# Attention kernel: row sums as a tiled product with ones, inverses spread through DRAM, GpSimd normalising one head later, turned inputs over three banks

## The diff under test

- The row sums become two matmuls with a 128x64 block of ones, one for each half of the columns, into the two partition halves of `ps_max[1]`. Each sum then stands on 64 partitions. They now come before the turning of the maxima and wait for the maxima's reduction instead of for ScalarE's copy of them.
- The turning of widened inverses is gone. ScalarE copies the sums to SBUF (`inv_cols`, under the name `sums`) and `ps_o` unnormalised to `oT`. Two DMAs take one row of each half to a 32x32 square, VectorE inverts it, one DMA writes it to DRAM, and two DMAs read it back, spread over 64 partitions each.
- GpSimd multiplies `oT` by the inverses, at the head after the next; VectorE no longer does so.
- The first q and k products of a head come before the first row product, which now waits for the copy of the sums.
- The turned tiles of the next batch's input use three banks and four `xhat` buffers instead of one bank and two buffers; six of the eight are turned at place 6 and two at place 7, and the order around them is rewritten.
- The last head divides out of `ps_max[1]` directly.

```diff
-                def sum_rows(b, h, rows_kept):
-                    pe.wait_ge(max_row_done, rows_kept)
+                def sum_rows(b, h, all_max):
+                    pe.wait_ge(neg_max_done, all_max)
                     pe.wait_ge(acc_done, 56 * b + 7 * h + 7)
-                    for m in range(4):
-                        for half in range(2):
-                            r = 4 * half + m
-                            ins = pe.matmul(ps_max[0][:, 2 * m + half:2 * m + half + 1], acc[:, r * P:(r + 1) * P],
-                                            ones[:, :], start=True, stop=True)
+                    for half in range(2):
+                        ins = pe.matmul(ps_max[1][half * DH:(half + 1) * DH, :], ones[:, :],
+                                        acc[:, half * HALF:(half + 1) * HALF], start=True, stop=True)
                     ins.then_inc(sum_done, 1)
-                def spread_inv(b, h):
...
+                def begin_head(b, h):
+                    if h >= 1:
+                        p_at_v(b, h - 1, 4)
+                        sum_rows(b, h - 1, 8 * b + h + 1)
+                    turn_max(b, h)
+                def plain_head(b, h, last):
+                    begin_head(b, h)
+                    free_of_qk(b, h + 1, 0)
+                    project_qk(b, h + 1, 1, 0, 4)
+                    rows(b, h + 1, 0, 1)
+                    project_qk(b, h + 1, 1, 4, 8)
+                    rows(b, h + 1, 1, 2)
+                    project_qk(b, h + 1, 1, 8, 12)
+                    rows(b, h + 1, 2, 3)
+                    scores(b, h, 0, 1)
+                    rows(b, h + 1, 3, 4)
+                    scores(b, h, 1, 3)
...
+                        if j == 0:
...
+                            if h >= 2:
+                                pe.wait_ge(sum_copied, 8 * b + h - 1)
...
+                def store_o(b, h):                      # ScalarE
+                    act.wait_ge(sum_done, 8 * b + h + 1)
+                    if h >= 1:
+                        act.wait_ge(o_done, 8 * b + h)
+                    act.activation(sums[:, :], ps_max[1][:, :], ACT.Copy).then_inc(sum_copied, 1)
+                    act.wait_ge(pv_done, 8 * b + h + 1)
+                    act.wait_ge(oT_free[h % 2], 128 * b + 16 + 32 * (h // 2))
+                    act.activation(oT[h % 2][:, :], ps_o[:, :], ACT.Copy).then_inc(o_copied, 1)
...
+                def square_sums(b, h):                  # DMA queue
+                    sp.wait_ge(sum_copied, 8 * b + h + 1)
+                    for half in range(2):
+                        sp.dma_start(sums_sq[16 * half:16 * half + 16, :],
+                                     sums[DH * half:DH * half + 1, :].rearrange("o (r n) -> o r n", r=16)).then_inc(sums_in, 16)
+                def spread_inv(b, h):
+                    sp.wait_ge(recip_done, 8 * b + h + 1)
+                    sp.dma_start(inv_scratch[h % 2].rearrange("a (r n) -> (a r) n", r=16), inv_sq[:, :]).then_inc(inv_out, 16)
+                    sp.wait_ge(inv_out, 128 * b + 16 * h + 16)
+                    for half in range(2):
+                        sp.dma_start(inv_cols[DH * half:DH * half + DH, :],
+                                     inv_scratch[h % 2][half:half + 1, :].broadcast_to([DH, HALF])).then_inc(inv_in, 16)
...
+                def normalise_o(b, h):                  # GpSimd, called as (b, h - 2) before add_probs(b, h, 1)
+                    pool.wait_ge(o_copied, 8 * b + h + 1)
+                    pool.wait_ge(inv_in, 256 * b + 32 * h + 32)
+                    pool.tensor_tensor(oT[h % 2][:, :], oT[h % 2][:, :], inv_cols[:, :], ALU.mult).then_inc(o_done, 1)
...
+        def turn_bank(t):
+            bank = ps_misc if t in (4, 5, 6) else ps_max[1] if t in (1, 3) else ps_max[0]
+            return bank[:, :].rearrange("p (k n) -> p k n", k=KC)
...
+                def turning_head(b, h):                 # TensorE, place 6
+                    begin_head(b, h)
+                    free_of_qk(b, h + 1, 0)
+                    project_qk(b, h + 1, 1, 0, 4)
+                    pe.wait_ge(max_row_done, 8 * b + h + 1)
+                    turn_xhat(b + 1, 0, turn_bank(0))
+                    project_qk(b, h + 1, 1, 4, 8)
+                    pe.wait_ge(sum_copied, 8 * b + h)
+                    turn_xhat(b + 1, 1, turn_bank(1))
+                    project_qk(b, h + 1, 1, 8, 12)
+                    free_of_xhat(b + 1, 0)
+                    turn_xhat(b + 1, 2, turn_bank(2))
+                    scores(b, h, 0, 1)
+                    free_of_xhat(b + 1, 1)
+                    turn_xhat(b + 1, 3, turn_bank(3))
+                    scores(b, h, 1, 3)
+                    free_of_xhat(b + 1, 3)
+                    rows(b, h + 1, 0, 2)
```

More of the change, by code:

```diff
@@ L31 @@
 V_ROWS = [1, 4, 7, 10]
[L32 to L33 removed]
+XHATS = 4
 EPS = 1e-5
@@ L211, in store_o, with head @@
                                      oT[h % 2][half * DH:(half + 1) * DH, :]).then_inc(oT_free[h % 2], 16)
[L213 to L231, removed]
+                def head(b, h, last):
+                    if h == 2 and not last:
+                        sp.wait_ge(xhat_done, 8 * b + 8)
+                        for i in range(4):
+                            load_x(b + 1, i)
+                    if h == 5 and last:
+                        sp.wait_ge(xhat_done, 8 * B)
+                        for i in range(2):
+                            sp.wait_ge(oT_free[i], 16 + 128)
+                        sp.dma_start(stage[:, 0], chunks_of(o_scratch)[0]).then_inc(pass2_in, 16)
+                        sp.dma_start(stage[:, 1], w_r.rearrange("(k p) n -> p k n", p=P)).then_inc(pass2_in, 16)
+                    if has_next(b, h, 1, last):
+                        copy_qk(b, h + 1, 0)
+                    place_max_row(b, h)
+                    if h >= 1:
+                        square_sums(b, h - 1)
+                    if h >= 2:
+                        store_o(b, h - 2)
+                    if has_next(b, h, 1, last):
+                        copy_qk(b, h + 1, 1)
+                    if h >= 1:
+                        spread_inv(b, h - 1)
@@ L233, in _ @@
                 copy_qk(0, 0, 0)
                 copy_qk(0, 0, 1)
-                copy_qk(0, 1, 0)
-                place_max_row(0, 0)
-                copy_qk(0, 1, 1)
+                head(0, 0, False)
+                head(0, 1, False)
                 with sp.Fori(0, B - 1) as b:
-                    heads(b, False)
-                heads(B - 1, True)
-                store_o(B - 1, HEADS - 1)
+                    for h in range(2, HEADS + 2):
+                        head(b, h, False)
+                for h in range(2, HEADS):
+                    head(B - 1, h, True)
@@ L284, in _, with head @@
                 pool.tensor_tensor(wv_lo[:, :, :], wv_raw, f32(wv_hi[:, :, :]), ALU.subtract).then_inc(wv_lo_done, 1)
[L286 to L294, removed]
-                with pool.Fori(0, B - 1) as b:
-                    heads(b, False)
-                heads(B - 1, True)
+                def head(b, h, last):
+                    if h >= 2:
+                        normalise_o(b, h - 2)
+                    if h == 5 and not last:
+                        rstd_of(b + 1)
+                    for j in range(1, TT):
+                        add_probs(b, h, j)
+                head(0, 0, False)
+                head(0, 1, False)
+                with pool.Fori(0, B - 1) as b:
+                    for h in range(2, HEADS + 2):
+                        head(b, h, False)
+                for h in range(2, HEADS):
+                    head(B - 1, h, True)
+                normalise_o(B - 1, HEADS - 2)
             @block.vector
@@ L348, in store_v, with reduce_max @@
                     dve.tensor_tensor(v[:, t, :], v_bank(b, t), bv[:, :], ALU.add).then_inc(v_stored, 1)
[L350 to L355, removed]
+                def reduce_max(b, h, first, end):
+                    for j in range(first, end):
+                        r, kh = rows_of(j)
+                        dve.wait_ge(rows_done, 128 * b + 16 * h + j + 1)
+                        dve.tensor_reduce(half_max[:, r, kh:kh + 1], ps_max[(j + 1) % 2][:, :], AX_X,
+                                          ALU.max).then_inc(max_done, 1)
                 def join_max(b, h):
@@ L389, in _ @@
                 for half in range(2):
[L390 to L395, removed]
+                    store_qk_lo(0, 0, half, (ps_misc, ps_o)[half])
+                for t in range(4):
+                    reduce_max(0, 0, 3 * t, 3 * t + 3)
+                    store_v(0, t)
+                reduce_max(0, 0, 12, 16)
                 join_max(0, 0)
-                def head(b, h, last, first=False):
+                def plain_head(b, h, last):
                     place = h % HEADS
-                    bx = b + 1
-                    bv_ = b + h // HEADS
-                    more = has_next(b, h, 1, last)
                     extra = not last
@@ L405, in head @@
```

(294 more changed lines are left out.)

384 lines of the change are left out of this document (96 added, 288 removed).

## The computation

```python
qk = x @ W_qk + b_qk                                   # x is layer-normed before
qk = qk.reshape(b, s, H, D_HEAD, 2); q, k = qk[..., 0], qk[..., 1]
v = (x @ W_v + b_v).reshape(b, s, H, D_HEAD)
sim = jnp.einsum('bihd,bjhd->bhij', q, k) * scale
attn = jax.nn.softmax(sim, axis=-1)
o = jnp.einsum('bhij,bjhd->bihd', attn, v).reshape(b, s, V_DIM)
y = _layernorm(o @ W_out + b_out, ln_gamma, ln_beta)
```

## Where the time went without the edit

| | before |
|---|---|
| median of three (lowest to highest) | 2963.3 us (2961.91 to 2963.69) |
| the profiled execution | 2955.59 us, span 2953.8 us |
| PE busy | 2775.7 us (94%) |
| DVE busy | 1795.2 us (61%) |
| POOL busy | 1342.6 us (45%) |
| ACT busy | 1223.7 us (41%) |
| granted TensorE clock, mean | 0.972 |

### Profiler output for the unedited kernel

The page is one execution under the profiler, slowest core; times in us unless marked ns, Lnnn a source line. Parts: engine busy times, 40 slices in busy tenths (PEclk is TensorE's granted clock), DMA queues, the critical chain, the costliest instruction groups (busy, mean ns, idle before and its releaser), DMA issues. The chain is left out here.

```text
span 2953.8 us, 37679 instructions
## 1 busy us (share of the span) xinstructions
PE 2775.7 (94%) x12400; PEld 1947.1 (66%) x12400; DVE 1795.2 (61%) x2888; ACT 1223.7 (41%) x1657; POOL 1342.6 (45%) x675
## 2 busy tenths in 40 slices
PE   5999999999999999999999999999959999999999
PEld 4666666566666656666665666666547777777777
DVE  5555455545645554664555456455368888888885
ACT  2334243334423432442343244233445655565554
POOL 2565355445535644563555365356613233332332
PEclk9999999999999999999999999999969999999999
DMA  3110111021111101111110111011031212111120
GB/s 100 54 26 22 52 29 26 18 55 29 26 47 27 29 22 52 31 24 50 23 33 22 48 29 29 15 29 54 22 100 58 71 57 71 60 67 67 61 71 29
DMA packets 72641, 128.39 MB, mean 43 GB/s; under 512 B 11024, under 2 KB 11536, under 8 KB 72464
## 3 DMA queue, kind: packets, MB, share of 16 engines
q1 hardware_dynamic: 72464, 126.14, 15.2%
HBM read 58.73 MB, written 33.55 MB: 31 GB/s over the span
## 5 line engine op out<-in xcount | busy, mean ns | idle before, releaser
L272 POOL TENSOR_TENSOR acc<-acc,probs 128x1024 f32<-128x1024 f32 x384 | 914.6, 2382 | 238.3 <-ACT probs L501 210.5
L354 DVE TENSOR_REDUCE half_max<-ps_max 128x1 f32<-128x512 f32 x1024 | 684.1, 687 | 524.8 <-PE ps_max L606 511.9
L501 ACT ACTIVATE probs<-ps_st 128x1024 f32<-128x1024 f32 x512 | 522.0, 1023 | 652.0 <-PE ps_st L626 633.0
L268 POOL TENSOR_TENSOR acc<-probs 128x1024 f32<-128x1024 f32 x64 | 152.9, 2389 | 786.9 <-ACT probs L501 786.9
L635 PE MATMUL ps_o<-probs,v 128*64 128x512 f32 x2048 | 468.5, 599 | 6.1 <-issue 6.1
L606 PE MATMUL ps_max<-kA,qA 128*128 128x512 f32 x1024 | 409.5, 428 | 30.8 <-DVE half_max L354 15.9
L625 PE MATMUL ps_st<-qA,kA 128*128 128x512 f32 x1024 | 424.3, 414 | 0.3 <-ACT probs L501 0.3
L626 PE MATMUL ps_st<-qB,kB 65*128 65x512 f32 x1024 | 412.7, 403 | 0.0
L635 PEld LDWEIGHTS ps_o<-probs,v 128*64 128x64 f32 x2048 | 136.1, 137 | 271.1 <-issue 240.2
L606 PEld LDWEIGHTS ps_max<-kA,qA 128*128 128x128 f32 x1024 | 194.4, 194 | 149.9 <-DVE half_max L354 49.5
L484 ACT ACTIVATE kA<-ps_misc,bqk 64x512 fp32r<-64x512 f32 x127 | 86.6, 682 | 430.1 <-PE ps_misc L569 427.3
(11 more groups left out here) (166 smaller groups left out, 4548.2 us busy)
## 6 DMA issues: line engine op xcount, KB each, us to landing
stage<-in_L_attn_x_dram SPq DMA_DIRECT2D x32, 512.0 KB, 5.8
qA<-qA SPq DMA_DIRECT2D x128, 128.0 KB, 2.2
kB<-kA SPq DMA_DIRECT2D x128, 128.0 KB, 2.3
o_scratch<-oT SPq DMA_DIRECT2D x128, 128.0 KB, 2.3
stage<-o_scratch SPq DMA_DIRECT2D x16, 1024.0 KB, 5.6
xc<-in_L_attn_x_dram SPq DMA_DIRECT2D x16, 1024.0 KB, 5.2
out_dram<-gate SPq DMA_DIRECT2D x64, 256.0 KB, 2.0
probs<-in_L_attn_W_qk_dram SPq DMA_DIRECT2D x4, 512.0 KB, 9.8
```

The costliest lines, as they stand in the source:

```text
L268: pool.tensor_tensor(acc[:, :], probs[:, 0, :], probs[:, 1, :], ALU.add).then_inc(acc_done, 1)
L272: pool.tensor_tensor(acc[:, :], acc[:, :], probs[:, j, :], ALU.add).then_inc(acc_done, 1)
L354: dve.tensor_reduce(half_max[:, r, kh:kh + 1], ps_max[(j + 1) % 2][:, :], AX_X, ALU.max).then_inc(max_done, 1)
L501: act.activation(probs[:, j, :], ps_st[j % 2][:, :], ACT.Exp).then_inc(exp_done, 1)
```

## A guess before measuring

TensorE, busy for 94% of the span, was taken to set the pace of the attention pass. Savings of 104 us at the head boundaries and 15 us from three banks led to a forecast of 2848 us, between 2815 and 2895.

## Timing with the edit

The kernel now needs 3.7% less time.

The changed kernel took 2854.6 us (median of four, 2849.87 to 2859.82) beside 2963.5 us for the kernel before on the same chip: a ratio of 0.9631, 95% interval 0.961 to 0.9653. That is 109 us less; 2848 us was forecast.

The account below looks back on a forecast made before the run.

Parts of the forecast that it names:

- TensorE sets the pace: Attention pass: TensorE busy 94% of the span, so what leaves its stream leaves the time unless another engine takes over.
- The size a head: Head boundary: net saving of about 1.65 us a head.
- sums and turning of the maxima: Head boundary: two new matmuls 0.91 us plus turning about 0.15, so 1.05 instead of 2.51 us.
- the wait of the first row product for the copied sums: Head boundary: new wait for ScalarE's copy, mostly covered by four q and k products; 0.25 us left for it.
- the turning of the inverses: TensorE's stream: this turning goes, saving 0.36 us a head.
- the 0.1 that was to be saved behind it: Behind the turning of the inverses: a slow start of about 0.1 us goes as well.
- The size over all heads: Head boundaries: about 1.65 us a head makes 104 us over 63 heads.
- No other engine took over: Head boundary: sums hardly wait for GpSimd; its added multiplication, about 1.2 us, fits its idle time; DMAs have a whole head.
- The feared chain: Head boundary: late GpSimd delays ScalarE's copy; 2.5 us a head against 1.65 saved gives 3015 us; slower overall 0.05.
- The three banks: Turning of the next batch's input: waits such as 0.77 us for VectorE go, perhaps 2 us a batch, 15 us in all.
- the boundary's term: Head boundaries: 104 us saved over 63 heads.

## Afterwards

### Why the prediction was right

The kernel went from 2963.5 to 2854.6 us; 2848 us had been forecast, from 104 us at the head boundaries and 15 us at the turning of the next batch's input. (These two add up to 119 us, which would give 2844.) In what follows a head is the time from one of ScalarE's copies of the row maxima to the next, and its place is its number in the batch, 0 to 7; at places 6 and 7 the next batch's input is turned, and a plain head is one at places 2 to 5.

**Main cause: TensorE's stream at the boundary between two heads became shorter, and TensorE sets the pace.** Eight matmuls with one output column each (1.94 us), a wait for ScalarE (0.43) and a turning of inverses (0.36) gave way to one pair of tiled matmuls of 0.95 us. A plain head went from 27.62 to 25.97 us. That TensorE's stream is what counts was tried by issuing the pair of sums a second time: each plain head grew by 0.86 us, the slot of the second pair, and the kernel took 2900.2 us. With the turning of the inputs put back and only the new sums, inverses and boundary kept, the kernel took 2832.5 us: this part alone carries more than the whole gain.

**The size a head: right.** 1.65 us was forecast, 1.65 measured for an undisturbed head. The terms: sums and turning of the maxima 0.98 us (1.05 forecast), the wait of the first row product for the copied sums 0.17 (0.25 forecast), the turning of the inverses 0.36 as forecast; the 0.1 that was to be saved behind it is taken up by other shifts as small.

**The size over all heads: too small.** Over the attention heads this part gave 120 us (from 2052.4 to 1932.4 us between the first and the last copy of the maxima), not 104. What is over goes at least in part with TensorE's clock. Before, some heads took 29.2 instead of 27.6 us, at a granted clock of 0.94 against 1.00 in their neighbours (places 1 and 5 of the second batch among them); after the change places 2 to 4 have none such. My estimate from the granted clock of every head (one less the clock, times the head's length) is that the lower level cost at most 56 us of attention before and at most 20 with the turning put back. Against this, TensorE's waits for instructions at the edge of the loop over batches grew from 6.1 to 13.8 us, and at place 7 the first row product waits 1.3 us a batch for the copied sums. Why the clock fell less often was not tried.

**No other engine took over at the boundary of a plain head: right.** The feared chain was that ScalarE's copy of the sums waits for GpSimd's multiplication behind its last addition. The trace after has GpSimd done at 460.44 and the copy beginning at 461.31. The sums' way through DRAM lands in 1.7, 1.3 and 2.8 us, in a head of 26 us, and GpSimd's multiplication is not found waiting for it.

**The three banks: wrong, in sign.** They were to save 2 us a batch, 15 us in all, by taking away waits for the one bank. As the change was made, the rewritten turning (three banks, four buffers, a new order, normalisations moved to place 5) cost time: with the turning put back as it was, the kernel took 2832.5 us, 22 us less than with the whole change. Two things were left out of this term, and they pull against each other.

- The rewritten turning saved more than forecast where the inputs are turned. At the last two places of a batch the heads went from 30.37 and 47.39 us (turning put back) to 29.98 and 42.38. With the turning put back the waits for the one bank are 12.3 us in all; the rest of this saving came with the new order, the moved normalisations and the clock, which no run separates.
- To feed the earlier turning, four normalisations moved to place 5, behind the tenth reduction, and this cost 8.2 us a batch (34.27 against 26.11 us). There GpSimd adds without a gap. A normalisation that takes 0.5 us with GpSimd idle took 2.6 to 2.7 us beside an addition (8.15 us for four, of which the last came behind the additions); TensorE had no free bank for its row products and stood for 5.41 us; after that its steps were 0.43 us instead of 0.235 for some five microseconds, the granted clock of that head being 0.90 against 1.00 in its neighbours, that is, a part of it at 1.2 instead of 2.4 GHz.

Both runs that took the collision away agree. With the normalisations moved between the first reductions, before GpSimd begins, place 5 fell to 26.28 us and the kernel to 2790.4 us; with VectorE's order left alone and GpSimd's additions at that place cut to 8 columns it fell to 26.09 and 2787.8 us. So without the collision the rewritten turning as a whole is worth some 42 us (attention heads 1932.4 to 1890.5), and as built it lost 17 (1932.4 to 1949.0).

The step that failed is thus that of the three banks, +15 us where the runs show -17: it counted the waits that go and put nothing for what the moved work meets in its new place. It was hidden in part by the boundary's term, which was 16 us too small: 120 - 17 = 103 us in the attention heads against 119 forecast, the rest lying ahead of the first and behind the last copy of the maxima. That the total came out within 7 us of the forecast although one term had the wrong sign is luck.

The trace of the kernel before would have shown the risk beforehand, in VectorE's and GpSimd's timelines at place 6:

```profile
508.25 0.99 DVE L324 TENSOR_SCALAR xhat<-stage,mean_var,rstd 128x512 f32<-128x512 f32 x2
522.37 1.48 DVE L324 TENSOR_SCALAR xhat<-stage,mean_var,rstd 128x512 f32<-128x512 f32 x1
524.97 1.38 DVE L324 TENSOR_SCALAR xhat<-stage,mean_var,rstd 128x512 f32<-128x512 f32 x1
...
521.19 9.91 POOL L272 TENSOR_TENSOR acc<-acc,probs 128x1024 f32<-128x1024 f32 x4
```

The normalisations took 0.5 us each before GpSimd's additions began and 1.38 to 1.48 during them. The Trainium skill has the rule, in "SBUF — State Buffer", section "Who interferes with whom": `tensor_scalar` and copies on VectorE can enter a mode that takes the port pair shared with GpSimd, the first to issue holds it for the whole instruction, and the other is blocked until then. The trace agrees: beside additions of about 2.4 us each, three normalisations took 2.56 to 2.72 us, and a run of five additions was no slower (12.27 us) than elsewhere (14.66 us for six). The same page says that on this chip `tensor_reduce` does not contend; here reductions took 0.69 us also during the additions.

### What to carry to other kernels

Where one engine is busy without gaps, count the slots that a change takes out of its stream at a boundary; here that sum was right to a tenth of a microsecond a head. When a change moves work on another engine, look up what runs beside it in its new place: here the same instruction was five times as long there, and the stall of 5.41 us that followed also cost clock behind it. A total that comes out as forecast does not show that its terms did; a table of the time by stage does.

### What was not expected of the hardware

- VectorE's normalisation of 128x512 values took 0.5 us alone and 2.6 to 2.7 us when it began beside one of GpSimd's additions of 2.4 us; a copy of only 128x8 values took 1.72 us there instead of 0.17. GpSimd's additions were not slowed.
- TensorE's wait of 5.41 us cost more than itself: eleven or so steps of 0.43 us instead of 0.235 followed, about 2 us more a batch.
- At the edge of the loop TensorE waits for instructions, up to 2.4 us a pass after the change (12.9 us in six times) against up to 1.3 us before (6.1 us in six times); what set that length was not tried.
